# Attention search and two local layers: one copy for maxima and queries, paced layer loads, new orders

**Profile.** The page is one execution under the profiler, slowest core; times in us unless marked ns, Lnnn a source line. Parts: engine busy times, 40 slices in busy tenths (PEclk is TensorE's granted clock), DMA queues, the critical chain, the costliest instruction groups (busy, mean ns, idle before and its releaser), DMA issues. The chain is left out here.

```text
span 198.8 us, 6680 instructions; the slowest of 8 cores (193.4 to 198.8 us)
## 1 busy us (share of the span) xinstructions
PE 185.0 (93%) x2545; PEld 134.4 (68%) x2545; DVE 149.9 (75%) x348; ACT 136.8 (69%) x320; POOL 107.2 (54%) x196
## 2 busy tenths in 40 slices
...
GB/s 106 115 284 54 214 124 106 212 235 215 197 49 3 3 3 3 0 3 3 3 17 43 31 26 0 49 8 30 0 43 17 0 5 54 57 5 27 3 0 54
DMA packets 9195, 11.94 MB, mean 60 GB/s; under 512 B 1566, under 2 KB 6216, under 8 KB 9164
## 3 DMA queue, kind: packets, MB, share of 16 engines
...
## 5 line engine op out<-in xcount | busy, mean ns | idle before, releaser
L1097 DVE TENSOR_REDUCE gm<-pair 128x2 f32<-128x1024 f32 x32 | 37.9, 1217 | 9.2 <-PE pair L630 9.1
L630 PE MATMUL pair<-vt,probs 128*64 128x65 f32 x1024 | 36.9, 228 | 3.1 <-issue 3.1
L630 PEld LDWEIGHTS pair<-vt,probs 128*64 128x64 f32 x1024 | 33.1, 141 | 9.2 <-issue 5.9
L838 ACT ACTIVATE probs<-pair 128x1024 f32<-128x1024 f32 x32 | 32.3, 1022 | 5.5 <-PE pair L630 5.1
L1232 POOL TENSOR_TENSOR rn<-rn,neg_half 128x8 f32<-128x8 f32 x16 | 27.1, 1695 | 1.3
L630 PE MATMUL pair<-wqkv,h_t 128*128 128x512 f32 x48 | 24.3, 604 | 0.0
L982 DVE TENSOR_TENSOR work<-pair,rot 128x512 f32<-128x512 f32 x32 | 21.2, 679 | 1.3 <-ACT work L838 1.2
L630 PE MATMUL pair<-heat 128*128 128x512 bf16 x71 | 19.8, 428 | 0.9 <-POOL heat L1241 0.9
L1232 POOL TENSOR_TENSOR work<-work,rn 128x512 f32<-128x512 f32 x16 | 16.6, 1042 | 5.5 <-DVE work L982 4.4
L838 ACT ACTIVATE wexp<-pair,wm 128x128 f32<-128x128 f32 x64 | 17.9, 379 | 2.3 <-DVE wm L1162 2.2
L1312 POOL CAST gb<-gm 128x4 bf16<-128x4 f32 x16 | 3.2, 199 | 23.3 <-DVE gm L1097 23.3
...
## 6 DMA issues: line engine op xcount, KB each, us to landing
...
```

The source lines that it names most:

```text
L630: return pe.matmul(b_out, lhsT, rhs, start=start, stop=stop, skip_group_check=True)
L838: return act.activation(dst, src, fn, **kw)
L1097: m = dve.tensor_reduce(gm[:, i % STEP_BUFFERS, s % 2, :], bank("max", s, k), AX, ALU.max, negate=True)
```

**Old kernel.**

- time, median of 3 runs (lowest, highest): 200.6 us (198.62, 201.99)
- the profiled execution: time, span of its slowest core: 200.58 us, 198.8 us
- spans of cores 0 to 7: 197.2, 198.8, 194.3, 196.9, 197.5, 193.4, 193.6, 198.0 us
- busy on core 1: PE, DVE, ACT, POOL: 185.0, 149.9, 136.8, 107.2 us
- PE busy of core 1 in 30-40, 40-50, 50-60, 60-70 us: 8.72, 6.86, 10.00, 10.00 us
- ACT busy of core 1 in the same four: 6.57, 3.37, 8.29, 9.05 us
- granted clock of core 1 in the same four: 1.00, 0.71, 0.95, 1.00
- moved by core 1's DMA engines in the same four: 164, 222, 116, 3 GB/s
- PE busy of cores 0 to 7 in 40-50 us: 8.67, 6.86, 9.08, 6.27, 6.57, 8.77, 9.04, 6.85 us

**Computes.**

```python
# x: (8, 512, 128); one sequence per core
xn = ln(x, g1, b1)
q, k = heads(xn @ Wq.T + bq) / sqrt(8), heads(xn @ Wk.T + bk)     # 16 heads of 8
v    = (xn @ Wv.T + bv).reshape(b, n, 8, 8)                        # 8 values, shared
score = softmax(einsum('bihd,bjhd->bhij', q, k))
out   = einsum('bhij,bjrd->bihrd', score, v)                       # 8 results a head
comp  = softmax(concat([qv, out]) @ Ws.T + bs, axis=3)             # choose among them
x1    = x + lin((comp * out).sum(3), Wf, bf)
x1    = x1 + lin(relu(lin(ln(x1, g2, b2), Wr1, br1)), Wr2, br2)
x     = layernorm(x + x1)
y = x
for l in range(2):                                   # 8 heads of 64, windows of 64
    h = shift_token(y)
    q, k, v = split(h @ wqkv[l])
    q, k = rotary_xpos(l2norm(q) * qs[l], l2norm(k) * ks[l])
    y = y + local_attention(q, k, v) @ wo[l]
    a, g = split(ln(shift_token(y)) @ w1[l] + b1[l])
    y = y + (a * gelu(g)) @ w2[l] + b2[l]
x = layernorm(x + y)
```

**Modification.** For each step, one matmul now brings the q rows of the step into the bank in which the maxima are turned, and one copy of 66 rows brings both into `qs`; before, two copies took two rows each. The layer loads are 16 single transfers, each behind a named value product of the search, and the first transposes of a layer wait for that layer's loads alone. Ahead of the first transposes stand 16 warming matmuls instead of 41. On ScalarE the first two loads come ahead of the table load; the lists of all engines have a new order.

```diff
 "PE":
-    x_turn.0+29@0 x_turn.1+2@1 proj.0+3@0 proj.1@1 spread.1.0+10@0 spread.0.0@1 spread.1.1@2 spread.3.1@3 spread.3.0@4
-    max.1.0@01 spread.2.0@5 max.3.0@23 spread.2.1@4 spread.0.1@5 max.2.0+1@23 max.0.0@45 max.2.1@01 max.3.1+4@23 v_proj@6
-    gturn.1.0@4 gturn.0.0@5 max.4.0+4@01 st.2.0@45 max.5.0@23 st.0.0+3@01 max.2.2@45 max.5.1+2@23 st.1.0@01 pv.2.0@6
+    x_turn.0+4@0 x_turn.1+2@1 proj.0+3@0 proj.1@1 spread.1.0+10@0 spread.1.1@1 spread.0.0@2 spread.0.1@3 max.1.0@01
+    spread.2.0@4 max.0.0@23 spread.3.0@5 max.1.1@01 spread.2.1@6 max.0.1@23 gturn.0.0@5 spread.3.1@4 max.2.0+3@01 st.1.0@45
+    max.3.0@23 v_proj@6 st.0.0@45 max.0.2@01 gturn.0.1+1@2 gturn.1.0@3 max.2.1@45 max.3.1@01 st.2.0@23 pv.0.0@6 max.6.0@45
...
 "ACT":
-    warm load_cols load_ident x_feat.0 x_feat.1 hi.0 hi.1 mid.0 mid.1
+    load_ident load_cols warm x_feat.0 x_feat.1 hi.0 hi.1 mid.0 mid.1
...
 "DVE":
-    ln1_stats.0 ln1_stats.1 ln1_norm.0 ln1_norm.1 weigh squares
+    ln1_stats.0 ln1_stats.1 weigh ln1_norm.0 ln1_norm.1 squares
...
-LOADS = 6
+LOADS, FIRST = (9, 7), (2, 1)
+
+def paced_by(l, i):
+    n = 3 * i // 2 if l == 0 else 13 + 2 * i
+    return "pv", n % SLOTS, n // SLOTS
...
-            add(("gturn", g, k), "PE", [("gsplit", g, k), ("load_values",)], "one", [("gcopy", g, k, r) for r in range(2)])
-            for r in range(2):
-                add(("gcopy", g, k, r), "ACT", [("gturn", g, k)])
+            add(("gturn", g, k), "PE", [("gsplit", g, k), ("load_values",)], "one", ("gcopy", g, k))
+            add(("gcopy", g, k), "ACT", [("gturn", g, k)])
...
                     elif kind == "gturn":
                         pe.wait_ge(*upto("gsplit", g, k))
+                        n = gb.shape[-1]
+                        mm(z[0:n, 0:2 * P].rearrange("p (u n) -> p u n", u=2), identb[:, 0:n], qs[:, 2 * g:2 * g + 2, tokens_of(k)],
+                           True, False)
                         for u in range(2):
-                            m = mm(z[0:gb.shape[-1], u * P:(u + 1) * P], gb[:, step_of(g, k) % STEP_BUFFERS, u, :], identb[:, :])
+                            m = mm(z[0:n, u * P:(u + 1) * P], gb[:, step_of(g, k) % STEP_BUFFERS, u, :], identb[:, :], False, u == 1)
...
                     elif kind == "h_turn":
-                        for k in range(LOADS):
-                            pe.wait_ge(*upto("load_layers", k))
+                        if name == first_turn[l]:
+                            pe.wait_ge(*upto("load_layers", l, 0))
+                            pe.wait_ge(*upto("load_layers", l, LOADS[l] - 1))
...
                     elif kind == "gcopy":
-                        rr = slice(BLOCK * r + MAX_ROW, BLOCK * r + MAX_ROW + MAX_ROWS)
-                        m = A(qs[rr, 2 * g:2 * g + 2, k * P:(k + 1) * P],
-                              bank("gturn", g, k)[rr, 0:2 * P].rearrange("p (u n) -> p u n", u=2), ACT.Copy)
+                        n = gb.shape[-1]
+                        m = A(qs[0:n, 2 * g:2 * g + 2, tokens_of(k)],
+                              bank("gturn", g, k)[0:n, 0:2 * P].rearrange("p (u n) -> p u n", u=2), ACT.Copy)
...
                     elif kind == "load_layers":
                         for a in range(2):
                             sp.wait_ge(*upto("stack", a, QUADS - 1))
-                        for dst, src in layer_loads[3 * k:3 * k + 3]:
-                            sp.dma_start(dst, src).then_inc(s, 16)
+                        sp.wait_ge(*upto(*paced_by(l, i)))
+                        sp.dma_start(*layer_loads[l][i]).then_inc(s, 16)
```

More of the change, by code:

```diff
@@ new lines @@
+        max.3.0@23 v_proj@6 st.0.0@45 max.0.2@01 gturn.0.1+1@2 gturn.1.0@3 max.2.1@45 max.3.1@01 st.2.0@23 pv.0.0@6 max.6.0@45
+        st.3.0@23 max.7.0@01 pv.2.0@6 max.5.0@23 max.4.0@45 max.1.2+1@01 pv.1.0@6 pv.3.0@2 gturn.3.0@3 max.4.1@45 gturn.2.0@6
+        max.5.1@01 st.5.0+1@23 gturn.0.2+1@4 gturn.1.1@5 st.4.0@67 max.6.1@23 max.7.1@01 pv.5.0@4 gturn.2.1@5 out_turn@2
+        st.6.0@67 pv.4.0@3 st.7.0@01 max.7.2@67 pv.6.0@4 st.1.1@23 max.4.2@01 pv.7.0@5 st.2.1@67 max.5.2@23 st.0.1@01
+        gturn.3.1@4 pv.1.1@5 max.0.3@67 st.4.1@23 max.6.2@01 pv.0.1@5 pv.2.1@4 max.1.3@23 max.4.3@01 st.3.1@67 pv.4.1@4
@@ new lines @@
+        st.5.1@23 max.2.2@67 pv.3.1@5 st.6.1@01 max.3.2@23 pv.5.1@4 out_back@5 st.7.1@01 max.5.3@67 max.3.3@23 pv.6.1@4
+        att_turn.0@5 gturn.2.2@0 gturn.3.2@1 gturn.1.2@4 wf.0@5 st.0.2@67 st.1.2@23 max.2.3@01 pv.7.1@5 pv.0.2@6 n2_turn.0@7
+        st.3.2@01 st.2.2@45 max.6.3@23 pv.1.2@7 pv.3.2@6 gturn.1.3@2 m1.0.0@3 m1.0.1@4 st.4.2@01 max.7.3@67 pv.2.2@3 st.5.2@45
+        st.6.2@01 pv.4.2@2 att_turn.1@4 m2.0@5 gturn.0.3@6 wf.1@4 pv.5.2@3 st.7.2@01 st.0.3@67 pv.6.2@4 pv.7.2@5 n2_turn.1@6
@@ new lines @@
+        h_turn.0.0@7 st.1.3@01 gturn.2.3@4 gturn.3.3@5 m1.1.1@6 m1.1.0@2 qk.0.0.1@7 qk.0.0.0@3 m2.1@2 st.2.3@01 pv.0.3@6
+        pv.1.3@2 st.4.3@45 st.3.3@01 pv.2.3@6 pv.4.3@7 st.5.3@01 st.7.3@45 pv.3.3@6 h_turn.0.1@0 att_turn.2@1 v.0.0@2 wf.2@3
+        qk.0.1.0@6 st.6.3@01 pv.7.3@3 pv.5.3@7 pv.6.3@3 qkT.0.0.0@2 qkT.0.0.1@6 qk.0.1.1@7 n2_turn.2@3 s.0.0@01 m1.2.1@6
+        m1.2.0@2 m2.2@6 v.0.1@3 qkT.0.1.0@2 pT.0.0.1@6 pT.0.0.0@0 att_turn.3@1 wf.3@6 h_turn.0.2@2 o.0.0.1@1 o.0.0.0@0
+        qk.0.2.1@6 n2_turn.3@7 qk.0.2.0@3 m1.3.0@2 m1.3.1@7 qkT.0.1.1@0 oT.0.0@1 m2.3@2 s.0.1@67 wo.0.0@2 v.0.2@0 h_turn.0.3@1
@@ new lines @@
+        shift.0.0@2 qkT.0.2.1@4 pT.0.1.0@5 qk.0.3.1@1 qk.0.3.0@3 n_turn.0.0@2 pT.0.1.1@4 qkT.0.2.0@5 o.0.1.0@6 o.0.1.1@7
+        mg.0.0.0@2 mg.0.0.2@4 mg.0.0.1@5 s.0.2@01 oT.0.1@6 v.0.3@2 qkT.0.3.1@7 wo.0.1@3 ma.0.0.0@6 ma.0.0.2@4 ma.0.0.1@5
+        qkT.0.3.0@3 shift.0.1@6 mlp2.0.0@4 pT.0.2.0@7 pT.0.2.1@5 h_turn.1.0@4 s.0.3@01 o.0.2.1@3 o.0.2.0@2 n_turn.0.1@5
+        qk.1.0.0@4 oT.0.2@3 qk.1.0.1@5 mg.0.1.0@2 wo.0.2@3 pT.0.3.1@7 mg.0.1.2@6 mg.0.1.1@4 pT.0.3.0@0 shift.0.2@3 o.0.3.1@7
+        o.0.3.0@1 v.1.0@0 oT.0.3@1 ma.0.1.0@2 ma.0.1.1@4 ma.0.1.2@7 n_turn.0.2@6 qkT.1.0.0@3 wo.0.3@1 mlp2.0.1@7 mg.0.2.0@6
@@ new lines @@
+        shift.0.3@1 mg.0.2.1@0 h_turn.1.1@7 qkT.1.0.1@6 mg.0.2.2@2 ma.0.2.0@3 qk.1.1.0@7 ma.0.2.1@6 ma.0.2.2@0 n_turn.0.3@1
+        qk.1.1.1@3 mg.0.3.0@2 mg.0.3.2@6 mlp2.0.2@0 mg.0.3.1@1 s.1.0@45 h_turn.1.2@2 ma.0.3.2@1 ma.0.3.1@0 v.1.1@6 ma.0.3.0@2
+        qkT.1.1.0@7 qk.1.2.0@1 mlp2.0.3@0 qk.1.2.1@2 h_turn.1.3@3 pT.1.0.1@0 pT.1.0.0@4 qkT.1.1.1@5 qk.1.3.0@7 qk.1.3.1@3
+        s.1.1@45 o.1.0.0@2 o.1.0.1@6 qkT.1.2.0@1 v.1.2@0 oT.1.0@6 qkT.1.2.1@2 pT.1.1.1@4 pT.1.1.0@1 wo.1.0@6 s.1.2@23 o.1.1.0@1
@@ new lines @@
+        o.1.1.1@0 qkT.1.3.1@7 v.1.3@5 pT.1.2.0@4 qkT.1.3.0@0 shift.1.0@1 pT.1.2.1@6 oT.1.1@7 s.1.3@23 o.1.2.0@4 o.1.2.1@0
+        n_turn.1.0@5 wo.1.1@1 pT.1.3.1@0 oT.1.2@4 shift.1.1@1 pT.1.3.0@2 mg.1.0.0@5 o.1.3.1@0 o.1.3.0@3 wo.1.2@4 oT.1.3@0
+        mg.1.0.1@2 shift.1.2@3 mg.1.0.2@5 n_turn.1.1@4 ma.1.0.0@1 wo.1.3@0 mg.1.1.2@2 mg.1.1.1@1 mg.1.1.0@4 shift.1.3@5
+        ma.1.1.2@0 n_turn.1.2@1 ma.1.1.1@2 ma.1.1.0@3 ma.1.0.2@4 ma.1.0.1@6 mg.1.2.1@7 mg.1.2.0@1 mg.1.2.2@0 mlp2.1.1@3
+        n_turn.1.3@2 ma.1.2.2@0 mlp2.1.0@1 mg.1.3.2@3 mg.1.3.0@2 ma.1.2.0@0 mg.1.3.1@1 ma.1.2.1@5 ma.1.3.2@4 ma.1.3.0@3
@@ L101 @@
+        ma.1.3.1@2 mlp2.1.2@5 mlp2.1.3@4
     """,
     "ACT": """
[L103 to L106, removed]
@@ L115 @@
[L115 to L118, removed]
@@ L119 @@
[L119 to L123, removed]
@@ L124 @@
-        p_feat.1.3.0 keep.1.1 p_feat.1.3.1 keep.1.2 n_feat.1.0 n_feat.1.1 o_f.1.3 gelu.1.1.0 n_feat.1.2 gelu.1.1.2 gelu.1.1.1
-        gelu.1.0.0 gelu.1.2.2 gelu.1.0.2 gelu.1.2.0 keep.1.3 gelu.1.2.1 gelu.1.0.1 n_feat.1.3 gelu.1.3.0 gelu.1.3.2 gelu.1.3.1
+        load_ident load_cols warm x_feat.0 x_feat.1 hi.0 hi.1 mid.0 mid.1 lay_k.1 lay_k.0 lay_q_end.3 lay_q_end.2 lay_k.2
+        lay_k.3 gcopy.0.0 probs.1.0 probs.0.0 gcopy.0.1 gcopy.1.0 probs.2.0 raw.0.0 probs.3.0 raw.2.0 raw.1.0 gcopy.3.0 raw.3.0
@@ new lines @@
+        gcopy.2.0 probs.5.0 gcopy.0.2 gcopy.1.1 probs.4.0 raw.5.0 gcopy.2.1 probs.6.0 raw.4.0 probs.7.0 probs.1.1 raw.6.0
+        raw.7.0 probs.2.1 probs.0.1 raw.1.1 gcopy.3.1 probs.4.1 lexp.0 raw.2.1 raw.0.1 probs.3.1 probs.5.1 raw.4.1 raw.3.1
+        probs.6.1 raw.5.1 out_copy probs.7.1 raw.6.1 att_feat.0 gcopy.2.2 gcopy.3.2 probs.0.2 gcopy.1.2 raw.7.1 probs.1.2
+        n2_feat.0 probs.3.2 raw.0.2 lexp.1 probs.2.2 raw.3.2 raw.1.2 relu.0.0 relu.0.1 probs.4.2 gcopy.1.3 probs.5.2 att_feat.1
+        raw.2.2 probs.6.2 gcopy.0.3 probs.7.2 probs.0.3 raw.4.2 raw.6.2 raw.5.2 raw.7.2 n2_feat.1 h_feat.0.0 probs.1.3 relu.1.0
@@ new lines @@
+        relu.1.1 lexp.2 gcopy.3.3 gcopy.2.3 sq.0.0.1 sq.0.0.0 probs.2.3 raw.0.3 probs.4.3 probs.3.3 raw.1.3 raw.2.3 probs.5.3
+        raw.3.3 att_feat.2 h_feat.0.1 probs.7.3 sq.0.1.0 raw.4.3 probs.6.3 raw.7.3 v_nat.0.0 raw.5.3 raw.6.3 qk_feat.0.0.0
+        qk_feat.0.0.1 n2_feat.2 lexp.3 sq.0.1.1 relu.2.0 relu.2.1 wexp.0.0.1 wexp.0.0.0 qk_feat.0.1.0 p_feat.0.0.1 att_feat.3
```

(116 more changed lines are left out.)

65 lines of the change are left out of this document (3 added, 62 removed).

**Outcome.** The kernel now needs 5.1% less time.

The changed kernel takes 189.4 us (median of 4 runs, 188.75 to 189.81), the kernel before 200.04 us beside it (198.62 to 201.99). The ratio is 0.9485, with a 95% interval of 0.9392 to 0.9579. In the profiled execution (188.75 us) the spans of the eight cores lie between 185.3 and 186.9 us; before they lay between 193.4 and 198.8.

What follows compares the result with a forecast made beforehand. TensorE was taken to bound the kernel in the search (about 30 to 100 us). 200.6 - 4.0 (start) - 3.5 (interruption) + 1.9 (added matmuls) = 195.0, less about 1 for shorter copy waits: 194.0 us, range 189.0 to 198.5.

Steps and rivals of the forecast that it cites:

- The start: Before the search's first transposes: 16 instead of 41 warming matmuls start them about 5.0 us earlier; 4.0 us gain kept.
- The reserve: At the start: spills and stack loads may move less, as first loads still fill the queues; 4.0 us kept of 5.0.
- The interruption: TensorE's 3.1 us stop at 42.5 us in a value product, read as instruction fetch behind layer loads; pacing gains 3.5 us.
- The merged copy: In the search: 16 ScalarE copies fewer, not on the path; added TensorE matmuls cost 1.9 us, shorter waits return about 1.
- The new orders: The other reorderings, counted as zero, with a wide range.

**Why the prediction was right in direction, and which step was off.**

**The main cause.** The gain of 10.6 us has two parts. Starting the search about 5 us earlier (16 warming matmuls instead of 41) and sending the layer loads in doses make 7.4 to 8.1 us of it (0.037 of 200 by the ratios, 200.62 - 192.49 by the medians): these two alone, put on the old orders and the old copies, brought 200.6 to 192.5 us. The rest, about 3 us, appears only with the merged copy: with the new orders, the paced loads and the short warming, but two copies, the kernel took 193.1 us, no better than with the old orders. Whether the merged copy would gain as much on the old orders was not run.

**The start** was counted as 4.0 us: 25 warming matmuls fewer let the first transposes start 5 us earlier, less something for transfers that cannot move along. Cutting these matmuls alone brought 3.6 us (196.66 beside 200.26). The reserve was right too: with the short warming and the paced loads on the old orders, six cores wait 1.1 to 3.0 us for keys that go through DRAM. The new orders work on the four directly laid slots first, and the wait shrinks to 0.5 us or less.

**The interruption** was read as instructions arriving late behind a flood of layer loads, and counted as 3.5 us. Taking the pacing out of the changed kernel costs 3.3 us by the medians (192.74 against 189.40) and 2.3 us by the ratios (0.0117 of 200), and brings the holes back on seven of eight cores; with paced loads, on old orders or new, no core waits like this for more than 0.7 us, and 30 of 40 for less than 0.2. That the flood makes the hole is shown. The size fits in part by luck: the prediction took 3.5 us instead of 4.5 because core 0 had no hole, but core 0 had two, of 1.21 and 1.97 us. That what comes late is instructions is not shown by a run, as none changed the instructions and nothing else; the traces speak for it in three ways. First, in the kernel before all eight cores stop at the same place of the stream, before the last nine matmuls of one value product, for 0.92 to 3.73 us, as in the timelines of cores 3 and 5:

```profile
44.37 0.51 PE L630 MATMUL pair<-vt,probs 128*64 128x65 f32 x9 [3.73 <-issue]
...
41.24 0.51 PE L630 MATMUL pair<-vt,probs 128*64 128x65 f32 x9 [1.23 <-issue]
```

Second, no semaphore stands at that place, and while core 1 stops, from 42.5 to 45.7 us, one transfer runs in each of two instruction queues beside 592 packets of loads (packets, MB, share):

```profile
q1 hardware_dynamic: 592, 0.55, 61.9%
q8 instruction: 1, 0.02, 1.8%
q14 instruction: 1, 0.01, 0.6%
```

Third, the holes end in step with the first of these queues, q8, which moves 0.34 MB in 21 transfers over the whole span, 16 KB each. In the kernel before, each of the eight holes, and the second one of core 0, ends 2.2 to 2.6 us after a transfer of q8. Under the flood that transfer runs at 39.0 to 43.5 us, as the next one after 24 to 28 us; with the same orders and the loads paced, the next one after 24 to 27 us runs at 34.2 to 37.0 us already, and no hole of 0.5 us is left. The profile does not say which engine the queue feeds, so the last link stays an inference.

The Trainium skill, page "Runtime: NRT & Kernel Launch", section "Instruction fetch mechanics", says that an engine's instructions are streamed in blocks of 16 KiB by a DMA queue of the sequencer's own, and that crossing a block's border is mostly hidden. The transfers of 16 KB agree with the block; "mostly hidden" holds here for the paced loads, and not under the flood, where the hole was up to 3.7 us.

**The merged copy is the step that failed.** For each step of the search, one copy on ScalarE replaces two, and TensorE gets one matmul more. The prediction put the copies "not on the path" because ScalarE had slack, counted the 16 added matmuls as 1.9 us of loss and shorter waits as 1 us of gain: 0.9 us of loss in all. The matmuls were not undersized (0.11 us each, 1.8 us at most), yet the merge is worth 2.9 to 3.7 us of gain (0.014 of 200 by the ratios; 193.09 - 189.40). Slack of an engine as a whole says nothing of a single link: maxima, their turning, the copies and the transposed scores are one chain. With the new orders TensorE stands at its end, and with two copies it waits 2.4 to 2.8 us for them on every core and 0.8 us for exponentials that start late; with one copy it waits 0.2 us at most for the copy. On core 6 this leaves TensorE idle 3.1 us longer up to the end of the search, which comes 2.7 us later; a lower granted clock from 90 to 100 us adds 1.2 us in the layers (0.83 with two copies, 1.00 with one). On the old orders no such wait showed, so the profile before could not give its size.

**The new orders** were counted as zero. With two copies that is about what they come to, 193.1 us with them and 192.5 us without, but as a sum of parts that cancel. In the median of the eight cores, both kernels with short warming, paced loads and two copies, the first value product comes 2.8 us earlier with them, yet the search ends 1.7 us later and the layers take 1.3 us longer; behind the last q, k or v product the new orders save 1.7 us, on every core (27.4 to 27.5 us before, 25.6 to 25.9 us after).

**The sum.** Predicted were 194.0 us, of a range from 189.0 to 198.5; measured were 189.4, just inside its lower end. The two large terms, start and interruption, came to 7.4 to 8.1 measured against 7.5 predicted. The 4.6 us between forecast and result are mostly the merge with the orders: 0.9 us of loss predicted, about 3 us of gain measured, which is 3.9; the rest is no larger than the spread of the runs.
